# Feed-forward rows transposed by DMA instead of TensorE, with the inputs prepared two pairs of tiles ahead

**Profiler page.** How to read it: one execution, slowest core, us unless ns; L and a number is a source line. 1 busy time by engine, 2 the same in 40 slices (tenths; PEclk the granted TensorE clock), 3 DMA queues, 4 the chain that set the end, 5 groups by cost and what they waited for, 6 DMA issues and landing times.

```text
span 414.2 us, 7221 instructions
## 1 busy us (share of the span) xinstructions
PE 393.7 (95%) x2400; PEld 299.0 (72%) x2400; DVE 240.0 (58%) x494; ACT 215.8 (52%) x313; POOL 195.4 (47%) x134
## 2 busy tenths in 40 slices
PE   2997999999999999999999999999989999999995
PEld 1985978988978978979889878888535555555542
DVE  4568568366235243351441445677687788788774
ACT  4433243253253677778665333221576767777661
POOL 1678684865965846748559400011043323423410
PEclk9999999999999999999999999999999999999999
DMA  7768898693625847867944165452000100100102
GB/s 247 296 223 287 265 323 270 201 349 119 186 86 190 299 162 217 323 206 190 340 153 156 67 168 183 131 174 100 2 2 27 51 25 25 51 25 25 50 0 78
DMA packets 19606, 64.96 MB, mean 157 GB/s; under 512 B 2052, under 2 KB 3076, under 8 KB 19204
## 3 DMA queue, kind: packets, MB, share of 16 engines
q1 hardware_dynamic: 19588, 64.73, 46.3%
HBM read 57.38 MB, written 7.34 MB: 156 GB/s over the span
## 4 chain that ended last, share of the span: by engine, by line
PE 87%; DVE 5%; ACT 2%; issue 2%; DMA 1%; POOL 1%; SPq 0%; POOLq 0%; DVEq 0%; ACTq 0%
PE bank L915 80%; PE bank L955 2%; PE bank L1069 2%; PE bank L972 2%; DMA wraw<-wqT 1%; PE bank L922 1%; DVE hid L789 1%; ACT hid L547 1%; DVE xb L622 1%; DVE hamax L798 1%; PE bank L1080 1%; PE bank L1028 1%; ACT hid L532 1%; POOL hq L362 1%; DVE yb L832 0%
## 5 line engine op out<-in xcount | busy, mean ns | idle before, releaser
L915 PE MATMUL bank<-ffn_ternary,xqT 128*128 128x512 bf16 (+1 forms) x336 | 70.8, 361 | 1.0 <-DVE hid L789 1.0
L362 POOL TENSOR_SCALAR hq<-hid 128x768 bf16<-128x768 f32 (+1 forms) x27 | 20.8, 779 | 85.8 <-ACT hid L547 85.8
L339 POOL TENSOR_TENSOR v_lo<-vraw,v_hi 125x1536 fp32r<-125x1536 f32 x16 | 56.1, 3508 | 1.3
L915 PEld LDWEIGHTS bank<-ffn_ternary,xqT 128*128 128x128 bf16 x336 | 32.2, 98 | 33.8 <-issue 2.4
L332 POOL TENSOR_TENSOR kT_lo<-kraw,kT_hi 128x1500 fp32r<-128x1500 f32 x16 | 50.3, 3141 | 1.3
L337 POOL TENSOR_SCALAR v_hi<-vraw 125x1536 fp32r<-125x1536 f32 x16 | 23.7, 1483 | 38.4 <-PE bank L915 29.2
L330 POOL TENSOR_SCALAR kT_hi<-kraw 128x1500 fp32r<-128x1500 f32 x16 | 25.2, 1577 | 33.9 <-PE bank L915 18.4
L789 DVE SCALAR_TENSOR_TENSOR hid<-bank,xdq,hid 128x512 f32<-128x512 f32 (+1 forms) x42 | 29.4, 703 | 16.4 <-ACT hid L532 15.7
L915 PE MATMUL bank<-xT_hi,wq_hi 128*128 128x224 f32 x128 | 36.8, 288 | 1.7 <-DVE xT_lo L628 1.7
L634 DVE TENSOR_TENSOR qT_lo<-bank,qT_hi 128x448 fp32r<-128x448 f32 x16 | 10.0, 625 | 45.5 <-ACT qT_hi L395 45.4
L915 PE MATMUL bank<-xT_lo,wq_hi 128*128 128x224 f32 x128 | 36.1, 282 | 0.0
(11 more groups left out here) (131 smaller groups left out, 1006.5 us busy)
## 6 DMA issues: line engine op xcount, KB each, us to landing
ffn_raw<-wffn SPq DMA_DIRECT2D x24, 704.0 KB, 6.0
vraw<-ctx SPq DMA_DIRECT2D x16, 768.0 KB, 5.2
kraw<-ctxT SPq DMA_DIRECT2D x16, 750.0 KB, 5.8
xb<-x SPq DMA_DIRECT2D x16, 224.0 KB, 5.7
o_dram<-ob SPq DMA_DIRECT2D x16, 224.0 KB, 5.3
ot<-o_dram SPq DMA_DIRECT2D x14, 256.0 KB, 2.7
x<-x SPq DMA_DIRECT2D x7, 512.0 KB, 3.7
out<-yb SPq DMA_DIRECT2D x14, 256.0 KB, 2.0
```

The costliest lines, as they stand in the source:

```text
L339: eng.tensor_tensor(vv[LO][0:CK, u, 0:3, :], vraw[0:CK, :, :], fr(vv[HI][0:CK, u, 0:3, :]), ALU.subtract).then_inc(v_split[u], 1)
L362: eng.tensor_scalar(hq[:, u, a], hid[:, u, a], -MAGIC, 1.0, ALU.add, ALU.mult).then_inc(hq_ok[u], 1)
L915: ins = nc.tensor.matmul(dst, a, b, start=(n == 0), stop=(n == len(pairs) - 1))
```

**Old kernel.**

- median of 3 runs: 415.89 us (415.56 to 417.08)
- the profiled execution: 416.03 us, its span 414.2 us
- TensorE busy: 393.7 us, 95% of the span
- VectorE, ScalarE, GpSimd busy: 240.0, 215.8, 195.4 us
- chain that ended last: TensorE 87%, VectorE 5%, ScalarE 2%
- granted TensorE clock: 1.0 in all slices

**Computes.**

```python
def bitlinear(x, w):                      # act_quant: rows to -128..127 by their largest value
    return einsum('bsd,hd->bsh', act_quant(x), weight_quant(w))   # weights to -1, 0, 1
...
x = x + tanh(g_xattn) * cross_attention(layernorm(x), ctx)
h = silu(bitlinear(n, w1)) * bitlinear(n, w3)        # n = layernorm(x), 512 -> 1408
x = x + tanh(g_ffn) * bitlinear(h, w2)               # 1408 -> 512
```

**Change tried.** The quantised rows, inputs and hidden alike, are transposed SBUF to SBUF by DMAs that the sync engine issues, in the same queue as the stores of the results. The PSUM banks that this frees give each of the three column chunks a pair of its own and the down-projection two banks. On TensorE the down-projection of a tile comes two tiles behind its up-projection. Centring, scaling and quantising of inputs run two pairs ahead, two of them before the feed-forward part begins. Rounding on ScalarE comes in one order in every tile. Only the last tile's hidden rows are transposed by TensorE. Some semaphores that served as markers are merged into one.

```diff
+        UP = [(banks[4], banks[5]), (banks[0], banks[1]), (banks[2], banks[3])]
+        Y_BANK = banks[6:8]
+        HC = (range(0, 6), range(6, FC))
+        END_PS = [banks[4][:, 0:3 * P].bitcast(bf16).rearrange("p (c t) -> p c t", c=6),
+                  banks[5][:, 0:5 * P // 2].bitcast(bf16).rearrange("p (c t) -> p c t", c=5)]
...
+            def turn_x(i, u, first=False):
+                eng.wait_ge(xq_ok[u], i + 1)
+                if not first:
+                    eng.wait_ge(ab_mm[2], 2 * i + u - 1)
+                eng.sem_inc(go, 1)
+                eng.dma_start_transpose(xqT[:, u, :, :], xq[:, u, :]).then_inc(xqT_in[u], 16)
+
+            def turn_h(i, u, first=False):
+                if not first:
+                    eng.wait_ge(w2_mm[u], i)
+                for n, a in enumerate(HALVES):
+                    eng.wait_ge(hq_ok[u], 2 * i + n + 1)
+                    eng.sem_inc(go, 1)
+                    eng.dma_start_transpose(hqT[:, u, HC[n].start:HC[n].stop, :], hq[:, u, a]).then_inc(hT_in[n][u], 16)
+
+            def store_y(i, u):
+                eng.wait_ge(y_ok[u], i + 1)
+                eng.dma_start(y_t[bass.ds(2 * i + u, 1), :, :].rearrange("a p d -> (a p) d"), yb[:, u, :]).then_inc(y_out[u], 16)
+
+            for u in range(2):
+                turn_x(0, u, first=True)
+            for u in range(2):
+                turn_x(1, u)
+                turn_h(0, u, first=True)
+            with eng.Fori(1, PAIRS - 1) as i:
                 for u in range(2):
-                    eng.wait_ge(y_ok[u], i + 1)
-                    eng.dma_start(y_t[bass.ds(2 * i + u, 1), :, :].rearrange("a p d -> (a p) d"), yb[:, u, :]).then_inc(y_out[u], 16)
+                    turn_x(i + 1, u)
+                    turn_h(i, u)
+                    store_y(i - 1, u)
+            turn_h(PAIRS - 1, 0)
+            store_y(PAIRS - 2, 0)
+            store_y(PAIRS - 2, 1)
+            store_y(PAIRS - 1, 0)
+            store_y(PAIRS - 1, 1)
...
+            for i in range(2):
+                for u in range(2):
+                    quant_x(i, u)
             for u in range(2):
                 quant_h(0, u)
-                quant_x(1, u)
-            with eng.Fori(1, PAIRS - 1) as i:
+                quant_x(2, u)
+            with eng.Fori(1, PAIRS - 2) as i:
                 for u in range(2):
                     quant_h(i, u)
-                    quant_x(i + 1, u)
+                    quant_x(i + 2, u)
...
-            def xqT_copy(i, u):
-                act.wait_ge(xq_mm[u], i + 1)
-                nc.scalar.copy(xqT[:, u, :, :], XQ_PS).then_inc(xqT_ok[u], 1)
-
-            def hT_copy(i, u, n=8):
-                act.wait_ge(h_mm[u], i + 1)
-                act.wait_ge(w2_mm[u], i)
-                nc.scalar.copy(hqT[:, u, 0:n, :], H_PS[0][:, 0:n, :]).then_inc(hT_a[u], 1)
+            def end_copy():
+                act.wait_ge(end_mm[0], 1)
+                act.wait_ge(w2_mm[1], PAIRS - 1)
+                nc.scalar.copy(hqT[:, 1, 0:6, :], END_PS[0]).then_inc(end_a, 1)
...
+            def tile(i, u, more=True, halves=HALVES):
+                for j in range(3):
+                    silu(i, u, j)
+                if more:
+                    center(i + 2, u)
+                round_h(i, u, halves)
...
+            def tile(i, u, first=False, after=True, more=True, last=False):
+                hidden(i, u, 0)
+                hidden(i, u, 1)
                 h_max(i, u, 0)
-                hidden(i, u, (2,))
+                hidden(i, u, 2)
                 h_max(i, u, 1)
                 h_scale(i, u)
-                x_scale(i + 1, u)
-                result(i + u - 1, 1 - u)
-
-            def end_pair(i, first=False, last=False):
-                hidden(i, 0, (0, 1))
+                if last:
+                    quant_last(i, u)
+                if after:
+                    x_dequant(u)
+                if more:
+                    x_scale(i + 2, u)
                 if not first:
+                    result(i - 1, u)
+                    dve.wait_ge(y_ok[u], i)
                 if not last:
-                    x_scale(i + 1, 0)
-                hidden(i, 1, (1,))
-                h_max(i, 1, 0)
-                hidden(i, 1, (2,))
-                hT_copy(i, 0)
-                h_max(i, 1, 1)
-                h_scale(i, 1, last)
-                if last:
-                    quant_last(i, 1)
-                else:
-                    x_scale(i + 1, 1)
-                    result(i, 0)
+                    y_scale(u)
...
+            def up(i, u, first=False):
+                pe.wait_ge(xqT_in[u], 16 * i + 16)
+                for j, (a, n) in enumerate(HCH):
+                    if first and j == 2:
+                        for s in x1_ok:
+                            pe.wait_ge(s, PAIRS)
+                    if not first:
+                        pe.wait_ge(h_ok[j], 2 * i + u)
+                    products(UP[j][0][:, 0:n], [(xqT[:, u, c, :], WQ[:, c, a:a + n]) for c in range(DC)])
+                    products(UP[j][1][:, 0:n], [(xqT[:, u, c, :], WQ[:, 4 + c, a:a + n])
+                                                for c in range(DC)]).then_inc(ab_mm[j], 1)
...
+            def down_part(u, chunks):
+                for c in chunks:
+                    ins = nc.tensor.matmul(Y_BANK[u][:, :], hqT[:, u, c, :], w2q[:, c, :], start=(c == 0), stop=(c == FC - 1))
+                return ins
...
+            def down(i, u, first=False):
+                pe.wait_ge(hT_in[0][u], 16 * i + 16)
+                if not first:
                     pe.wait_ge(y_ok[u], i)
+                down_part(u, HC[0])
+                pe.wait_ge(hT_in[1][u], 16 * i + 16)
+                down_part(u, HC[1]).then_inc(w2_mm[u], 1)
+
+            def transpose_end(n):
+                pe.wait_ge(h_ok[0], NT)
+                pe.wait_ge(last_q if n else hq_ok[1], 1 if n else 2 * PAIRS - 1)
+                for c in HC[n]:
+                    ins = nc.tensor.transpose(END_PS[n][:, c - HC[n].start, :], hq[:, 1, c * P:(c + 1) * P], identb[:, :])
+                ins.then_inc(end_mm[n], 1)
+
+            up(0, 0, first=True)
+            up(0, 1)
+            up(1, 0)
+            down(0, 0, first=True)
+            up(1, 1)
+            down(0, 1, first=True)
+            with pe.Fori(2, PAIRS) as i:
+                up(i, 0)
+                down(i - 1, 0)
+                up(i, 1)
+                down(i - 1, 1)
+            pe.wait_ge(hT_in[0][0], 16 * PAIRS)
+            pe.wait_ge(hT_in[1][0], 16 * PAIRS)
             pe.wait_ge(y_ok[0], PAIRS - 1)
-            down_part(PAIRS - 1, 0, banks[7], range(6))
-            transpose_h(PAIRS - 1, 1, last=True)
-            down_part(PAIRS - 1, 0, banks[7], range(6, FC))
-            for s in h_ok:
-                pe.wait_ge(s, 3 * PAIRS)
-            down_last(PAIRS - 1, 1)
+            down_part(0, range(0, 8))
+            transpose_end(0)
+            down_part(0, range(8, FC)).then_inc(w2_mm[0], 1)
+            transpose_end(1)
+            pe.wait_ge(y_ok[1], PAIRS - 1)
+            pe.wait_ge(end_a, 1)
+            down_part(1, HC[0])
+            pe.wait_ge(end_b, 1)
+            down_part(1, HC[1]).then_inc(w2_mm[1], 1)
```

More of the change, by code:

```diff
@@ L114, in flamingo_kernel @@
         oT = [sb(f"oT_{s}", [P, 2, DC, P], f32r, half2) for s in ("hi", "lo")]
+        hqT = sb("hqT", [P, 2, FC, P], bf16, half2)
+        xqT = sb("xqT", [P, 2, DC, P], bf16, half2)
         bn2 = sb("bn2", [P, NT * 6], fp32, half2)
@@ L359, in quant_h @@
                     eng.wait_ge(hr_ok[u], 2 * i + n + 1)
-                    eng.wait_ge(h_mm[u], i)
-                    eng.sem_inc(pool_go, 1)
+                    eng.wait_ge(hT_in[n][u], 16 * i)
+                    eng.sem_inc(go, 1)
                     eng.tensor_scalar(hq[:, u, a], hid[:, u, a], -MAGIC, 1.0, ALU.add, ALU.mult).then_inc(hq_ok[u], 1)
-            for u in range(2):
-                quant_x(0, u)
+            for i in range(2):
+                for u in range(2):
+                    quant_x(i, u)
             for u in range(2):
                 quant_h(0, u)
-                quant_x(1, u)
-            with eng.Fori(1, PAIRS - 1) as i:
+                quant_x(2, u)
+            with eng.Fori(1, PAIRS - 2) as i:
                 for u in range(2):
                     quant_h(i, u)
-                    quant_x(i + 1, u)
+                    quant_x(i + 2, u)
+            for u in range(2):
+                quant_h(PAIRS - 2, u)
             quant_h(PAIRS - 1, 0)
@@ L522, in center, with silu @@
                                      ACT.Identity, bias=nmean2[:, bass.ds(2 * i + u, 1)]).then_inc(xc_ok[u], 1)
-            def silu(i, u, j, first=False):
+            def silu(i, u, j):
                 c, n = HCH[j]
-                k, turn = bank_turn(u, j)
-                a = SPARE[0] if first and j == 2 else banks[k]
-                act.wait_ge(ab_mm[k], 3 * i + turn + 1)
+                act.wait_ge(ab_mm[j], 2 * i + u + 1)
```

(219 more changed lines are left out.)

36 lines of the change are left out of this document (15 added, 21 removed).

**After the run.** The edit saved 2.5% of the run time.

| | before | after |
|---|---|---|
| median | 416.49 us (4 runs, 415.56 to 418.24) | 405.54 us (4 runs, 403.98 to 407.89) |
| ratio | | 0.9749, 95% interval 0.9715 to 0.9783 |
| profiled execution, its span | 416.03, 414.2 us | 404.11, 402.3 us |
| TensorE busy | 393.7 us | 382.0 us |
| VectorE, ScalarE busy | 240.0, 215.8 us | 238.9, 193.8 us |

The four executions after the change lie at 404 and at 407 to 408 us; the profile is of one of the shorter. The spans are therefore compared with each other, and the medians with each other.

What follows compares the result with a forecast made beforehand. TensorE was taken to bound the feed-forward stage at 7.97 us a tile. From 415.9 us, 10.0 for twelve tiles and 3 for start and end came off, giving 402.9; predicted 403.0 us, range 399.5 to 414.

Steps and rivals of the forecast that it cites:

- TensorE sets the pace, and a tile loses 0.83 us: Feed-forward stage: TensorE runs without a gap; transposes and their waits leave it, 7.97 to 7.14 us a tile, 10.0 over twelve.
- VectorE stays under 7.14 us, and its loop with ScalarE at 6.95 us should just not bind: Feed-forward tile: VectorE and ScalarE lose copies and stay under 7.14 us; their loop, about 6.95 us, comes closest to binding.
- 1.5 us at the end: End of the kernel, where the last tile still goes through TensorE: about as much saved as the first pair's 1.5 us.
- 1.5 us at the start: First pair: waits for a product stay, so only the transposes and their own waits count, about 1.5 us saved.
- The DMAs are hidden: DMA transposes, about 490 KB a tile: 3.3 of 7.14 us; hidden rows ready some 8 us before their down-projection, hiding latency.
- The rival of 440 us: One queue carries all DMA transposes at a third of the load's rate: tile 10 us, kernel 440; slower by over 0.5%: 0.18.

**Why the prediction was right, and where it was too generous.**

The prediction was 403.0 us in a range of 399.5 to 414; the kernel went from 416.49 to 405.54 us (medians). The cause is a joint one. The DMAs take the fifteen transposes of a tile off TensorE, 0.83 us of 7.97, and the new order, with the down-projection two tiles behind and free of copies, lets TensorE use that room: its tile takes 7.13 us. Neither half brings it alone. With the transposes nearly removed from the kernel before, in its old order, it took 415.3 us, 7.86 a tile. With the new order and TensorE as busy as before, it took 413.1 us. With all of the change but the down-projection one tile behind instead of two, it took 417.1 us. What the extra PSUM banks give by themselves, and the inputs prepared further ahead, was not run.

**TensorE sets the pace, and a tile loses 0.83 us.** Right: 7.14 us was forecast, 7.13 measured. With idle transposes put back on TensorE in the last twelve tiles the tile was at 7.96 us again and the kernel at 413.1 us. But the step gave all to the transposes. A timeline of TensorE without gaps shows that TensorE is a bound, not that the next bound is far. In the old order it was 0.1 us away: second activation 0.7, second product 0.7, VectorE's copy of the transposed rows 0.45 with its hand-over, down-projection 2.4, the first two chunks of the next tile 3.5, and 0.2 back to ScalarE, 7.9 in all. With the copy moved ahead of the second product (transposes nearly gone, ScalarE's copy short) the kernel fell from 415.5 to 412.5 us and the tile from 7.86 to 7.66. TensorE's own work would be 7.24; for the 0.4 us that is left the rows name the wait of the third chunk for its bank, 0.20 to 0.28 us, and no run took that away by itself. The change breaks this loop as well, since no copy is left and the rows are a tile older.

**VectorE stays under 7.14 us, and its loop with ScalarE at 6.95 us should just not bind.** The loop is activation, product, maximum, scale, rounding, next activation. Its size was right. Near the end, as at the start, the chain of waits after the change steps by 6.96 us from product to product. Between, it runs over VectorE's own queue:

```profile
325.30 0.75 DVE hid L800
...
368.04 0.75 DVE hid L800
...
375.01 0.75 DVE hid L800
...
388.93 0.75 DVE hid L800
```

From 325.30 to 368.04 us it is six tiles in 42.74 us, 7.12 a tile, with no other engine in it. VectorE was judged by its busy time, 6.54 us a tile before and 6.53 after, but with the short gaps between its instructions its own queue takes as long as TensorE's 7.13 us. So the two engines are level in the middle, and how much shorter a tile would get with still less work on TensorE is not shown. It also keeps the loop from catching up: over the eleven tiles from the third to the last the products come 77.64 us apart (388.93 - 311.29) and TensorE's up-projections 78.40 us (382.96 - 304.56). That makes up 0.8 us in all, where 7.13 - 6.96 in each tile would have made up 1.9. The second product, which starts 6.73 us after its tile in the third tile, still starts 5.97 us after it in the last. So most of the lateness left by the first pair is still there, and it sets the end.

**1.5 us at the end.** This is the term that was mis-sized. The transposes and their waits there were to give 1.5 us. The last pair and the end together gave 1.0 us, where two tiles of 0.83 and these 1.5 make 3.2. TensorE is done with the last up-projection at 387.88 instead of 400.42 us, 12.5 us sooner, but from there to the end, for the same three down-projections and eleven transposes fewer, it takes 14.4 us instead of 13.8. It waits 1.73 us for the transposed rows of the last tile but one (issue to landing 2.7 us) and 1.14 us for GpSimd's last quantised rows; before, the waits there were 0.48 and 1.25 us. With the first pair's order altered so that the loop starts sooner, a wait of 2.05 us at the start went and the stretch from the first up-projection to the end fell by 1.0 us, not by 2.05: 0.9 us came back as shorter waits before the fourth tile and 0.2 at the end (1.91 instead of 1.73 us), because the loop had moved by 1.0 us only. Its last scale came 99.7 us after the first up-projection instead of 100.7. In the other direction, when TensorE's tile was made longer by 0.83 us, the waits at the end fell from 3.1 to 0.8 us.

**1.5 us at the start.** About right: 1.3 us in the first pair. The prediction expected the waits for a product there to stay, and they did (1.01 and 2.05 us). The first up-projection also started 1.2 us sooner in the profiled execution, but that start differs by up to 2.6 us between traces whose instructions ahead of it are the same, so it is no gain that these runs show.

**The DMAs are hidden.** Right in outcome: in the middle tiles TensorE never waits for one. The prediction took their bytes at the rate of a large load, 3.3 us a tile; the rate was the wrong measure. What a transpose costs is 1.2 to 1.3 us of the issuing queue, whatever its size here, and 2.5 to 2.7 us to landing; a tile uses 4.2 of 7.13 us. With the hidden rows' transposes doubled, one turn of the queue took 7.6 to 7.8 us and the kernel 410.1 us. The rival of 440 us, a tile at 10 us, would have needed more than twice the queue's time. The latency is covered by the order, not by the DMAs. In the changed kernel the rows of the tile that starts at 340.19 us are issued to the queue at 352.67 and its down-projection starts at 359.2, so they are ready 6.5 us ahead and not 8 as forecast, and the first part lands some 15.2 us after the start where it is wanted after 19.0. One tile behind TensorE wants it after 4.76 + 7.13 = 11.9 us; in the run of that order, where the loop is less late, it was there after 13.3.

The Trainium skill, in "VectorE: DVE Perf Modes", section "The three transpose paths", gives a transpose of 128x128 in bfloat16 as 390 ns on TensorE and 1309 ns by DMA. By that alone the change would look like a loss, fifteen blocks at 1309 ns being 19.6 us, an estimate from that page. The trace disagrees with both as prices of a stream: eleven on TensorE held the next matmul back by 0.61 us, and a DMA of four to six blocks kept its queue for 1.2 to 1.3 us.

**What to carry to other kernels.**

Before crediting an engine's saved time, look for the next bound: leave the suspected work out in the old order and see whether the stage gets shorter. Here 0.73 us left out of a tile gave 0.1. A transpose by DMA is cheap for TensorE but late, so it needs a consumer that comes late enough; one tile less of distance cost the whole gain. An engine's busy time isn't the time its queue takes: VectorE, busy for 6.53 us of a tile, had no room left in 7.13. And a chain hardly faster than the bound engine doesn't make up what it loses at the start; it is paid for at the end.

**What the runs showed of the hardware.**

- A DMA transpose kept the issuing queue for 1.2 us with four, five or six blocks of 128x128 (a plain store of 256 KB for 0.4 us). Five transposes and a store a tile, 6.8 us of instructions, took 7.6 to 7.8 us a turn.
- Over the stretch of one tile the DMA engines were busy for 0.43 of the time at 99 GB/s, against 0.09 at 33 GB/s before, and the packets of the kernel rose from 19606 to 46359. VectorE's maximum over 1024 columns took 1220 ns beside them and 1210 without.
- A transpose of 128x128 with nothing else to wait for added 0.056 us to TensorE's stream (0.61 / 11) at a granted clock of 1.0, both with real rows and with the identity.
- With the down-projection one tile behind, TensorE stood idle for 3.67 us, and the granted clock behind it was 0.50 for 2.1 us (five matmuls took 2.32 us, as long as ten at 1.00). Behind the wait of 2.05 us in the changed kernel 23 matmuls took 4.91 us, as in tiles without a wait.
